# Pieces of B split in the fourth phase instead of the fifth, another bank order in the fifth phase's second run, and earlier places for sums and copies

### What does this kernel compute?

```python
def reference(x, ids, base_weight, base_bias, lora_A_w, lora_B_w):
    # x (32, 128, 2048), base_weight (2048, 2048), 32 adapters of rank 16
    result = jnp.einsum('bsd,od->bso', x, base_weight) + base_bias
    h = jnp.einsum('bsd,brd->bsr', x, lora_A_w[ids])
    result = result + jnp.einsum('bsr,bor->bso', h, lora_B_w[ids])
    return x + result
```

### What was edited?

The second half of B (pieces 5 to 8) is loaded, split and stored in the fourth phase (P5), in the memory of `spare` (the same as `b_stack`), and not in the first run of the fifth phase (P4). In P4 the banks of the second run are taken in another order, and the two matmuls that open the BB banks are issued each ahead of one of its first two products, with a wait of their own. On VectorE, `cell_sums(g + 3)` comes ahead of the reads of the accumulator in the first run; in the second it stays behind them. On ScalarE, the first `pair_h_out` of the last phase comes later. Waits are changed to match.

```diff
-PIECE_IN = {P1: range(5), P4: range(5, 9)}
-PIECE_AT = (2, 4)
-
-PIECE_LOAD = {(P1, 1): 0, (P1, 3): 1, (P1, 6): 2, (P1, 9): 3, (P1, 12): 4}
+PIECE_IN = {P1: range(5), P5: range(5, 9)}
+
+PIECE_LOAD = {(P1, 1): 0, (P1, 3): 1, (P1, 6): 2, (P1, 9): 3, (P1, 12): 4,
+              (P5, 1): 5, (P5, 4): 6, (P5, 7): 7, (P5, 10): 8}
...
-AA, BB = (0, 2, 6), (1, 3)
+AA, BB = (2, 6, 0), (3, 1)
...
-            return piece_of(n, b_stack[:, part] if n < 5 else pool[:, PIECE_AT[part]].bitcast(f32r))
+            return piece_of(n, b_stack[:, part]) if n < 5 else spare[:, 1 - part].bitcast(f32r)
+
+        def piece_from(n):
+            return piece_of(n, pool[:, B_AT]) if n < 5 else spare[:, 0]
...
             def load_piece(n):
                 if n:
                     sp.wait_ge(piece_split, n)
-                if n == PIECE_IN[P4][0]:
-                    sp.wait_ge(pool_out[B_AT], DMA * STORES[P4][B_AT])
+                if n == PIECE_IN[P5][0]:
+                    sp.wait_ge(lora_done, TILES)
+                if n > PIECE_IN[P5][0]:
+                    sp.wait_ge(piece_out, DMA * (2 + 3 * (n - 1)))
...
             def load_cell_blocks(p, right):
                 if right and p == 1:
-                    sp.wait_ge(piece_out, DMA * (2 + 3 * 8))
+                    for b in CELL_BUFFERS[2]:
+                        sp.wait_ge(pool_out[b], DMA * STORES[P4][b])
...
-                    sp.wait_ge(lora_done, TILES)
+                    sp.wait_ge(piece_out, DMA * (2 + 3 * 8))
                     load_cell_a(0)
...
                 if p == 0:
                     store(Tile(P5, PAIRS - 1, 1))
-                if 1 <= p < 5:
-                    store_piece(PIECE_IN[P4][p - 1])
-                if p < 4:
-                    load_piece(PIECE_IN[P4][p])
                 sp.wait_ge(cell_lo_done, L4 * p + L4)
...
             def copy_m6(p):
 
                 act.wait_ge(cell_used, product_at(p, "s2") + 1)
-                if p == 0:
-                    act.wait_ge(yy_read, PAIRS)
-                    act.wait_ge(xx_read, PAIRS)
...
-                    if g < LEFTS and name == "a11" and 1 <= p < 5:
-                        piece_high(PIECE_IN[P4][p - 1])
...
                         if o == 1:
                             copy_product(p, 0)
-                            pair_h_out(p, 0)
+                            if p:
+                                pair_h_out(p, 0)
...
                             unit_high(10 + o)
+                        if p == 0 and o == 1:
+                            pair_h_out(0, 0)
...
                     cell_low(g + 2)
                     cell_a_low(g + 2)
+                    if g < LEFTS:
+                        cell_sums(g + 3)
...
-                    if g + 3 < CELLS:
+                    if g >= LEFTS:
                         cell_sums(g + 3)
...
-                    if g < LEFTS and name == "a11" and 1 <= p < 5:
-                        piece_low(PIECE_IN[P4][p - 1])
...
-                    pe.wait_ge(aa_read, PAIRS - 1)
+                    pe.wait_ge(aa_read, PAIRS - 2)
...
-                pe.wait_ge(xx_read, PAIRS)
-                pe.wait_ge(yy_read, PAIRS)
-                for b in BB:
-                    nc.tensor.matmul(acc_all[:, b], eye[:], w_hi[:, slot(P4, 2 * L4), AC:AC + BANK], start=True, stop=True)
                 for g in range(LEFTS, CELLS):
+                    if g - LEFTS < 2:
+                        pe.wait_ge((yy_read, xx_read)[g - LEFTS], PAIRS)
+                        nc.tensor.matmul(acc_all[:, BB[g - LEFTS]], eye[:], w_hi[:, slot(P4, 2 * L4), AC:AC + BANK],
+                                         start=True, stop=True)
                     right(g)
```

More of the change, by code:

```diff
@@ L179, in loads_before @@
                 n[b] += times * KC
-        n[B_AT] += len(PIECE_IN.get(q, ()))
+        n[B_AT] += len(PIECE_IN[P1]) if q == P1 else 0
         if q == P5:
@@ L345, in lora_kernel @@
         piece_out = sem("piece_out")
+        piece_in = sem("piece_in")
         bias_spread = sem("bias_spread")
@@ L618, in load_piece @@
                     what = bT[8 * q:8 * q + 8, :, half * HALF:(half + 1) * HALF].rearrange("a r n -> (a r) n")
-                sp.dma_start(piece_of(n, pool[:, B_AT]), what).then_inc(pool_in[B_AT], DMA)
+                landed = pool_in[B_AT] if n < 5 else piece_in
+                sp.dma_start(piece_from(n), what).then_inc(landed, DMA)
             def store_piece(n):
@@ L1044, in piece_high @@
             def piece_high(n):
-                act.wait_ge(pool_in[B_AT], DMA * (LOADS[P1 if n < 5 else P4][B_AT] + (n if n < 5 else n - 5) + 1))
+                if n < 5:
+                    act.wait_ge(pool_in[B_AT], DMA * (n + 1))
+                else:
+                    act.wait_ge(piece_in, DMA * (n - 4))
                 if n:
                     act.wait_ge(piece_out, DMA * (2 + 3 * (n - 1)))
[L1048 to L1051, removed]
+                nc.scalar.activation(piece_to(n, 0), piece_from(n),
                                      COPY).then_inc(piece_hi_done, 1)
@@ L1122, in copy_m1 @@
                 if p == 0:
-                    act.wait_ge(lora_done, TILES)
+                    act.wait_ge(piece_out, DMA * (2 + 3 * 8))
                 nc.scalar.activation(in_two(M1_OWN), two_banks(XX, AC, AC + BANK // 2), COPY).then_inc(m1_copied, 1)
@@ L1352, in piece_low @@
                 dve.wait_ge(piece_hi_done, n + 1)
-                nc.vector.tensor_tensor(piece_to(n, 1), piece_of(n, pool[:, B_AT]), piece_to(n, 0),
+                nc.vector.tensor_tensor(piece_to(n, 1), piece_from(n), piece_to(n, 0),
                                         ALU.subtract).then_inc(piece_split, 1)
```

### What does the profiler show before the change?

How to read it: one execution, slowest core, us unless ns; L and a number is a source line. 1 busy time by engine, 2 the same in 40 slices (tenths; PEclk the granted TensorE clock), 3 DMA queues, 4 the chain that set the end, 5 groups by cost and what they waited for, 6 DMA issues and landing times.

```text
span 1297.4 us, 18082 instructions
## 1 busy us (share of the span) xinstructions
PE 1266.8 (98%) x6938; PEld 1152.0 (89%) x6938; DVE 702.0 (54%) x1023; ACT 286.0 (22%) x532; POOL 102.4 (8%) x81
## 2 busy tenths in 40 slices
PE   9999999999999999999999997999999999989998
PEld 9999999999998888899999996988888888778887
DVE  5444344344545444543334475788644544688886
ACT  4111221111221000121111232323312222322221
POOL 0000010000000000000000000100000000042323
PEclk9999999999999999999999999999999999989999
DMA  5576774565777777766666657644568878956661
GB/s 203 178 260 244 259 256 152 220 243 205 266 262 266 245 245 250 246 223 211 211 219 243 225 183 238 229 157 168 200 240 297 294 262 283 346 201 237 238 226 72
DMA packets 94232, 298.51 MB, mean 230 GB/s; under 512 B 10162, under 2 KB 19426, under 8 KB 94178
## 3 DMA queue, kind: packets, MB, share of 16 engines
q1 hardware_dynamic: 94178, 297.86, 65.8%
HBM read 201.33 MB, written 97.01 MB: 230 GB/s over the span
## 4 chain that ended last, share of the span: by engine, by line
PE 89%; DVE 5%; DMA 3%; SPq 1%; issue 1%; ACT 1%; POOL 0%; DVEq 0%; ACTq 0%
PE acc L1887 28%; PE acc L1894 23%; PE acc L1880 18%; PE acc L2061 4%; PE acc L2063 4%; PE acc L2065 4%; DMA pool<-bT 2%; PE acc L2031 2%; PE acc L2030 2%; PE acc L2032 2%; PE acc L1940 1%; SPq L629 1%; DMA a_raw<-aT 1%; PE acc L1950 1%; PE acc L2085 1%
## 5 line engine op out<-in xcount | busy, mean ns | idle before, releaser
L1894 PE MATMUL acc<-w_lo,x_hi 128*128 128x320 f32 (+2 forms) x1664 | 545.2, 340 | 0.0
L1887 PE MATMUL acc<-w_hi,x_hi 128*128 128x352 f32 x1152 | 357.7, 324 | 1.0 <-ACT w_hi L1031 1.0
L1887 PE MATMUL acc<-w_hi,x_lo 128*128 128x352 f32 (+1 forms) x1152 | 354.3, 321 | 0.0
L1894 PEld LDWEIGHTS acc<-w_lo,x_hi 128*128 128x128 f32 x1664 | 310.7, 189 | 21.3
L1887 PEld LDWEIGHTS acc<-w_hi,x_hi 128*128 128x128 f32 x1152 | 214.6, 189 | 1.2 <-DVE w_hi L1331 1.2
L1887 PEld LDWEIGHTS acc<-w_hi,x_lo 128*128 128x128 f32 x1152 | 214.6, 189 | 0.0
L1023 ACT ACTIVATE x_hi<-pool 128x1024 fp32r<-128x1024 f32 x78 | 82.4, 1057 | 529.0 <-PE acc L1894 382.0
L1880 PE MATMUL acc<-w_hi,x_hi 128*128 128x512 f32 x512 | 196.1, 393 | 0.0
L1880 PE MATMUL acc<-w_hi,x_lo 128*128 128x512 f32 x512 | 196.0, 393 | 0.0
L1299 DVE TENSOR_TENSOR x_lo<-pool,x_hi 128x1024 fp32r<-128x1024 f32 x78 | 95.3, 1222 | 65.7 <-ACT x_hi L1023 65.7
L1880 PEld LDWEIGHTS acc<-w_hi,x_hi 128*128 128x128 f32 x512 | 95.6, 187 | 22.1
(11 more groups left out here) (135 smaller groups left out, 1638.8 us busy)
## 6 DMA issues: line engine op xcount, KB each, us to landing
pool<-xT SPq DMA_DIRECT2D x154, 512.0 KB, 5.6
pool<-wT SPq DMA_DIRECT2D x40, 512.0 KB, 5.2
out<-pool SPq DMA_DIRECT2D x36, 512.0 KB, 2.9
w_sums<-pool SPq DMA_DIRECT2D x32, 512.0 KB, 3.6
s_sums<-pool SPq DMA_DIRECT2D x32, 512.0 KB, 7.6
pool<-s_sums SPq DMA_DIRECT2D x32, 512.0 KB, 5.7
w_raw<-w_sums SPq DMA_DIRECT2D x30, 512.0 KB, 6.2
b_stack<-b_stacks SPq DMA_DIRECT2D x64, 200.0 KB
```

The costliest lines, as they stand in the source:

```text
L1887: return nc.tensor.matmul(acc[j][:, o, low:high], xs, w_hi[:, s, base + o * COLS_A + low:base + o * COLS_A + high], start=(k == 0 and part ...
L1894: return nc.tensor.matmul(acc[j][:, o, low:low + n], x_hi[:, j, k], w_lo[:, slot(ph, k), first:first + n], start=False, stop=end and (ph n ...
```

### How fast was the old version?

| | |
|---|---|
| time, median of 3 runs | 1295.51 us (1293.51 to 1300.44) |
| time of the profiled execution | 1299.13 us |
| its span | 1297.4 us |
| mean granted TensorE clock | 0.993 |
| TensorE busy | 1266.8 us (98%) |
| VectorE busy | 702.0 us (54%) |
| ScalarE busy | 286.0 us (22%) |
| GpSimd busy | 102.4 us (8%) |
| data moved | 298.51 MB, 230 GB/s |

### What did the forecast say?

TensorE should be the limit in the fifth phase; 18 us lost less 2 for small waits, plus 2 at the turn and 1 in the last phase, is 19 off 1295.5, or 1276.5 us, with 1271 to 1285 in 8 of 10 cases.

### What happened to the run time?

About level: a run takes 0.29% less time than it did.

The changed kernel took 1293.22 us (median of 20 runs, 1290.9 to 1294.65), the kernel before 1296.35 us (20 runs, 1293.51 to 1300.44); the ratio is 0.9971, 95% interval 0.9963 to 0.9979. The forecast was 1276.5 us with a range from 1271 to 1285, so the time lies 8 us above the range's upper end. The profiled execution took 1292.1 us, its span is 1290.3 us, its mean granted clock 0.993.

What follows compares the result with a forecast made beforehand.

Steps and rivals of the forecast that it cites:

- its first run lost 18 us: Fifth phase, first run: about 112 us, where eight pairs at full rate want 94; some 18 us lost, partly to clock.
- the loop through the pieces: Fifth phase, first run: the queue waits for each piece's split on VectorE, VectorE up to 6.6 us for a piece.
- the 3 us at the turn: Fifth phase, turn to second run: L2043 waits 3.0 us for L1509; the new bank order takes 2 us off.
- the 2 us left for small waits: Fifth phase, first run: of the 18 us lost, 2 us stay as small waits.
- should hide there: Fourth phase, TensorE full: four splits of some 1.2 us of VectorE, each with a load and three stores, cost nothing.
- The rival named ahead of the run: Fourth phase: late x blocks, four 6 us stalls of TensorE, 24 us against 19, giving 1300.5; slower by over 0.5%: 0.02.
- a copy on ScalarE that no longer stands behind another: Last phase, near its start: a 3.2 us wait for L1660; ScalarE's next copy no longer behind h, 1 us gained.

### Why was the prediction wrong?

**The fifth phase: right, and a little more.** The forecast said that its first run lost 18 us, mostly in the loop through the pieces, and that 16 of them and 2 of the 3 us at the turn would come back, 18 us. From the phase's first matmul to that of its second run the kernel before took 115.7 us and the changed one 96.7: 19.0 us came back. With the split mended it takes 93.7, which is 22.0 us off; the 2 us left for small waits weren't needed. The order of shares holds too: with only the sums, the banks and the later copy changed, this stretch took 110.4 us, so 16.7 of the 22.0 us belong to the pieces.

**The fourth phase: this is the step that failed.** The forecast said that four splits with their loads and stores "should hide there", because TensorE was full, VectorE had 23.91 busy us in 60 and DMA a share of 0.66. Its sum had no term for them. These are shares of busy time, and VectorE and DMA did have room. But the fifth phase then began at 760.6 us instead of 744.3, 16.3 us later. The main cause is shown: the transfer queue of this kernel has a fixed order and waits for each split before it stores the piece; on VectorE the split stood behind the weight sums, the weight sums behind blocks that this same queue had to issue, and the x blocks behind the stores. With VectorE's split put ahead of the weight sums, all transfers unchanged, the kernel took 1271.03 us, where the kernel before took 1297.38 in the same runs.

**It takes both halves.** The wait alone is harmless: with the wait kept and the stores left out the kernel took 1270.87 us, though the queue waited 21.9 us for the four splits. The stores alone are harmless: with them in place and the split ahead of the weight sums it took 1271.03 us, and the queue waited 8.5 us for the splits instead of 34.8. Without any of these pieces it took 1272.36, and the changed kernel 1293.22. Together they closed a loop: the stores take 4.0 us of the queue and the issues behind them are slow (three stores of weight sums 5.13 us, where it was 1.63), so the next round's blocks go out 9.1 us late, the split behind their sums is late, and the x block goes out 14.8 us late. How much of the stores' part is their time in the queue and how much their 1.5 MB a piece isn't separated. Of the 16.3 us TensorE stood idle for 13.0, 9.4 in four waits in the fourth phase and 3.6 right ahead of the fifth. The rest fits the granted clock, which was 0.91 in 680 to 700 and in 720 to 740 us, after TensorE had waited: 0.09 of 40 us is 3.6 us, an estimate.

**The rival named ahead of the run came close.** The prediction gave it as the strongest way to a slower kernel: the queue waits for each split, the x blocks come late, four stalls of 6 us. The late x blocks and the stalls came, at 16.3 us in all and not 24, so the net stayed faster. But the wait alone, which is all that the rival named, costs nothing (1270.87 us); that the stores close a loop through the weight sums stood in neither account. A slower kernel was given a chance of 0.02 and a time within 0.5%, which is what came, 0.04, although the code shows that in all four steps with a split the weight sums come first on VectorE (splits in tiles 2, 5, 8 and 11, counted from 0, and `prep` in the same four).

**The last phase.** The forecast gave 1 us, for a copy on ScalarE that no longer stands behind another. TensorE's wait for a low part of x near the start of the phase went from 3.2 to 3.0 us, and the phase from 175.6 to 172.5. With the split first and the clock at 1.00 throughout it was 170.5; in the five traces with the later copy it was 170.5 to 172.7. So 1 us was too small by this one trace of the kernel before, but how much the later copy did and how much the clock isn't settled: in the kernel before the granted clock was 0.79 in the ten us from 1141 and 0.87 in the next ten, in the changed one 0.83 and 1.00.

The forecast was 1295.5 less 19 us, or 1276.5, and the kernel with the loop opened took 26 us off. So the gain was there, larger than forecast in the fifth phase and by its trace in the last, and most of it was given back in the fourth phase, whose cost it had put at nothing.

### What carries over to other kernels?

Busy shares don't show that work moved into a half idle phase is free: here it sat in a queue of fixed order, between a wait and something urgent. Before such a move, write down for the queue what each wait needs, and whether that need goes through a transfer that the same queue has yet to issue; if so, the lateness can feed itself from round to round, as it did here. A wait in the queue is harmless while it is shorter than the queue's slack, as with the stores left out. The cheap cure here was the order on the engine that signals (the split ahead of the sums), and the sign to look for is a queue whose slack is going (67.1 us of waiting for results before, 14.0 after). And where two causes fit, take each away by itself: here the removal of either one ended the whole loss, and only the two runs together show that it takes both.

### What did the runs show of the hardware?

The issue of a transfer isn't of one price. Three stores of weight sums, 512 KB each, took the queue 1.63 us in the kernel before and 1.70 us with the piece stores left out, but 5.13 us in the changed kernel and 4.36 us in that with the split ahead of the weight sums, where the first of the piece's stores had been issued less than 9 us before them. The piece's own three stores took 4.0 us in the changed kernel and 3.9 to 4.0 in the kernel before, where they stood in the fifth phase; with the split first it was 3.0 to 4.7 us. One of the three takes up to 2.6 us in the changed kernel, with a median of 0.7. The Trainium skill, in "DMA: Bandwidth & Descriptors", section "Issuing engines are not separate DMA queues", says that the sequencer's time to start a DMA is "usually small relative to the DMA itself". For single transfers the trace agrees: 0.32 us for an x block in the kernel before, which lands in 5.7 us (median), and 1.7 us on average for each of the three stores of weight sums in the changed kernel, where such a store takes 7.4 us from issue to landing (median; 3.1 us in the kernel before). But the issues of a row add up, and the queue can issue nothing else in the meantime: here 5.13 us.

What the profile calls an issue is not the transfer: the x block issued at 636.84 us in 1.70 us could be copied at 647.66. "Perfetto Trace Analysis" of the Trainium skill, in its summary of the profiler window per engine type, says that for DMAs of this kind (HWDGE) the movement of data is hidden from the instruction's interval; the trace agrees.
